# The first 512 columns of a graph kernel in blocks of 192 and 320 instead of 256 and 256, and a product cut in two stretches

## Chip, cores, metric

One core of a Trainium2 chip runs the whole kernel. The metric is the device time of one execution in microseconds (us); TensorE is the matmul engine (PE in the profile), VectorE is DVE, ScalarE is ACT, GpSimd is POOL, and SyncE (SP) issues the big loads.

## What is computed

x has 5120 rows of 64 features and adj is a 5120 x 5120 matrix of fp32, 105 MB. Cut to what matters:

```
e   = x + par * (diag * x) @ W           # W, diag, par: one set for the first 2048 rows, one for the rest
h   = adj @ (adj.T @ e)
g   = layernorm(h) * gamma + beta
out = layernorm(x + g + x)
```

Each column block of adj is needed twice: as adj.T @ e, which gives the rows of y = adj.T @ e that belong to these columns, and as adj block @ y. So the matrix is read once, in column blocks.

## The kernel before

The columns of adj are cut into blocks, `WIDTH`: before, 256, 256 and then nine of 512. Each block comes in ten loads (`s` = 0 to 9) of 4 x 128 rows each, issued by SP at L317; a piece of one load is one row's part in the block, `WIDTH` fp32 numbers. The on-chip ring has two halves of 512 columns: blocks 0 and 1 share the first, block 2 takes the second, block 3 the first again, and so on.

*Multiply* (`multiply(b, s)`, L737; `behind` calls it for some loads). For one load TensorE does 8 matmuls, the weights being 128 x 64 of e_all and the moving side a panel of half the block's width. The two halves of the block go to the two halves of the array and to 2 x 64 rows of one bank. A fp32 matmul is two records in the trace, so a load is 16 records. Records of 128 columns belong to blocks 0 and 1, of 256 columns to the others.

*Turning y* (`turn_y`, L579). When the last load is multiplied, DVE transposes y in squares of 32, and ACT (`copy_y`, L408) and for the first three blocks DVE too (L587) copy it to the four groups of 32 partitions, `y_rep`, one half of the block after the other. The product of a block starts when the first half is there.

*Slots* (`turn(b, k)`, L569). For the product adj has to stand transposed. DVE transposes 64 columns of half of the rows in one instruction, into a *slot*. A block has `2 * SA[b]` slots, `SA` being its width over 64, the first `SA` for the first half of the rows (chunk 0) and the others for chunk 1. The buffer `turned` holds four slots (`R = 4`), so slot n waits until TensorE has used slot n - 4. All slots are numbered through, `FIRST[b]` being the first of block b. `y_after` says ahead of which slot DVE turns which block's y.

*Product* (`product(b, k0, k1)`, L782). A slot is 16 matmuls, 32 records, of 32 x 64 weights and 320 columns, in which four row groups and two column groups of the array work side by side. Results stay in four banks over a chunk; then ACT moves them (`move_sums`, L415 for block 0, L421 for the others) and GpSimd adds them up (L357). The first product slot of a chunk waits until the sums before it are out of the banks.

The order on every engine is written out by hand. TensorE's is a list of `behind` and `product` calls; the embedding e of x runs ahead of it in five batches (L713, L723 on TensorE, L533 and L538 on DVE), and loads of block 0 are multiplied between the batches. SP waits ahead of block 3's loads for all slots of blocks 0 and 1 (`t_ready`, L303).

Of the kernel before, what the change touches and what calls it, by code (L numbers as in the profile page):

```python
# [15 lines left out]
def gnn_layer(nc, x, adj, weights, diags, vectors, constants, n_users, out):  # L16
# [10 lines left out]
    N, D = x.shape  # L27
    NT = N // P
    SUP = 4
    NS = NT // SUP  # L30
    W = 512
    WIDTH = [W // 2, W // 2] + [W] * (N // W - 1)
    NB = len(WIDTH)
    BATCH = 8
    NBATCH = NT // BATCH
    PA = NT // 2
    PW = PA // 2 * Q
    GA = 2
    SLOT = GA * PA * Q
    SA = [w // (GA * Q) for w in WIDTH]  # L40
    FIRST = [2 * sum(SA[:b]) for b in range(NB + 1)]
    HALF = [0] + [b % 2 for b in range(NB - 1)]
    AT = [0, W // 2] + [0] * (NB - 2)
    COLUMN = [sum(WIDTH[:b]) for b in range(NB)]
    R = 4
    LAST, PREV = NB - 1, NB - 2
# [3 lines left out]
    OWN = 8  # L50
    NU = n_users // P
    UB = n_users // (P * SUP)
    assert D == 64 and PA % SUP == 0 and NU % BATCH == 0 and R <= SA[0] and SA[PREV] == SA[LAST] == 8 and PREV % 2 != LAST % 2

    with ExitStack() as ctx:  # L55
        def sb(name, shape):
# [51 lines left out]
        def rows_of(ap, k):  # L108

            t, n = NORM[k]  # L110
            return ap[:, t * D:(t + n) * D]

        def panels_of(ap, k):
            t, n = NORM[k]
            return ap[:, t:t + n]
# [23 lines left out]
        def ss_ps(k):  # L139
            at = 512 * (4, 6)[k % 2] + max(512, NORM[k][1] * D)  # L140
            return psum[:, at:at + NORM[k][1]]
# [68 lines left out]
        def panels(b):  # L210
            half = ring[:, HALF[b] * NT * W:(HALF[b] + 1) * NT * W].rearrange("p (t c) -> p t c", t=NT)
            return half[:, :, AT[b]:AT[b] + WIDTH[b]]

# [7 lines left out]
        def number(b, k):  # L221

            if b < PREV or k < SA[PREV] and b == PREV:
                return FIRST[b] + k
            n = FREE
            for of, k0, k1 in LATE:
                if of == b and k0 <= k < k1:
                    return n + k - k0
                n += k1 - k0
# [13 lines left out]
        def y_of(b, c, dh):  # L243

            q = 2 * c + dh
            return y_own[Q * q:Q * (q + 1), 0:WIDTH[b] // 2].rearrange("p (m d) -> p m d", d=Q)

        def y_to(b, c, dh, g):
            by_part = y_rep[b % 2][:, 0:2 * WIDTH[b]].rearrange("p (c m h d) -> p c h m d", c=2, h=2, d=Q)
            return by_part[Q * g:Q * (g + 1), c, dh]  # L250

        def sums_of(chunk, g):

            return h_sums[:, 4 * PW * chunk:4 * PW * (chunk + 1)].rearrange("p (t g i) -> p g t i", g=4, i=Q)[:, g]

        def moved(b, chunk):

            return 8 * (b - 1) + 4 * chunk if b < LAST else 8 * (PREV - 1) + 4

        def sums_in(b, chunk, g):  # L260
            return h_ps(b, chunk)[g][:, 0:PW].rearrange("p (t i) -> p t i", i=Q)
# [11 lines left out]
        def load_w(engine, h):  # L273
            engine.dma_start(w_block(h), weights.rearrange("(g d) c -> d g c", g=2)).then_inc(w_in, 16)
# [106 lines left out]
        @block.scalar  # L381
        def _(act):
            act.dma_start(const_sb, constants).then_inc(const_in, 16)
            load_w(act, 0)
            act.dma_start(vec_row, vectors).then_inc(vec_in, 16)
            act.dma_start(diag_sb.rearrange("s (a c) -> s a c", a=2),
                          diags.rearrange("(s a) c -> s a c", a=2)).then_inc(diag_in, 16)


            act.wait_ge(w_zeroed, 1)  # L390
            nc.scalar.activation(stat[:, 3:4], eps, ACT.Sqrt)

            for k in range(NBATCH):
                act.wait_ge(x_turned, k + 1)
                if k >= 2:
                    act.wait_ge(xw_ready, k - 1)
                nc.scalar.copy(xt_sb[k % 2], xt_ps[k % 2][:, :]).then_inc(xt_ready, 1)  # L397

            def copy_y(b, *halves):
                act.wait_ge(y_turned, b + 1)  # L400
                if b >= 2:

                    act.wait_ge(t_used, FIRST[b - 1])
                for c in halves or range(2):

                    for dh in range(1 if b < 3 else 2):
                        for g in range(4):
                            last = nc.scalar.copy(y_to(b, c, dh, g), y_of(b, c, dh))  # L408
                    last.then_inc(y_ready_a, 1)

            def move_sums(b, chunk):
                act.wait_ge(t_used, number(b, SA[b] * (chunk + 1) - 1) + 1)
                for g in range(4):
                    if b == 0:
                        nc.scalar.copy(sums_of(chunk, g), sums_in(b, chunk, g)).then_inc(h_out, 1)  # L415
                    else:
                        n = moved(b, chunk) + g
                        if n >= 2:

                            act.wait_ge(h_added, n - 1)  # L420
                        nc.scalar.copy(h_new[n % 2][:, :].rearrange("p (t i) -> p t i", i=Q), sums_in(b, chunk, g)).then_inc(h_moved, 1)  # L421

            copy_y(0)
            move_sums(0, 0)

            move_sums(0, 1)
            copy_y(1)
            move_sums(1, 0)

            copy_y(2, 0)  # L430
            move_sums(1, 1)
            copy_y(2, 1)

            move_sums(2, 0)
            move_sums(2, 1)
            copy_y(3)
            for b in range(3, NB):
                move_sums(b, 0)
                if b < LAST:
                    copy_y(b + 1)  # L440
                if b < PREV:
                    move_sums(b, 1)

            def square_h(k):
                if k == 0:

                    act.wait_ge(t_used, FREE + 16)
                if k == 0:
                    act.wait_ge(h_added, moved(LAST, 0) + 4)
                if k >= 2:  # L450
                    act.wait_ge(h_last, k - 1)
                nc.scalar.activation(rows_of(sq_all, k), rows_of(h_sums, k), ACT.Square, scale=D ** -0.5).then_inc(sq_ready, 1)

            def root_h(k):
                act.wait_ge(ss_ready, k + 1)
                nc.scalar.activation(panels_of(sd, k), ss_ps(k), ACT.Sqrt, bias=eps).then_inc(sd_ready, 1)

            def root_z(k):
                act.wait_ge(ss2_ready[k], 1)
                nc.scalar.activation(panels_of(sd2, k), panels_of(ss2, k), ACT.Sqrt, bias=eps).then_inc(sd2_ready[k], 1)  # L460

            def square_z(k):
                act.wait_ge(z_ready[k], 1)
                nc.scalar.activation(rows_of(sq_all, k), rows_of(x_all, k), ACT.Square, scale=D ** -0.5).then_inc(sq2_ready[k], 1)

            square_h(0)
            square_h(1)
            root_h(0)
            root_h(1)
            square_z(0)  # L470
            square_z(1)
            root_z(0)
            root_z(1)
            square_h(2)
            square_h(3)
            root_h(2)
            root_h(3)
            square_z(2)
            square_z(3)
            root_z(2)  # L480
            root_z(3)

        @block.vector
        def _(dve):
# [128 lines left out]
            y_after = {R - 1: 0, FIRST[1] + R: 1, FIRST[2] + 2: 2}  # L613
# [1 line left out]
                y_after[FIRST[b - 1] + SA[b - 1] + R] = b  # L615

            y_after[FREE + 8] = LAST
            y_after[FIRST[3] + R] = 3
            for b in range(NB):
                for k in range(2 * SA[b] if b < PREV else SA[b] if b == PREV else 0):  # L620
                    if number(b, k) in y_after:
# [71 lines left out]
        def _(pe):  # L693
# [63 lines left out]
            def product(b, k0, k1):  # L757

                for k in range(k0, k1):
                    multiply_slot(b, k)  # L760
# [49 lines left out]
            def behind(b, *loads):  # L810
                for s in loads:
                    multiply(b, s)
# [27 lines left out]


            behind(1, 0)
            product(0, 0, 4)
            behind(1, 1, 2, 3)
            product(0, 4, 8)
            behind(1, 4, 5, 6, 7, 8, 9)
            behind(2, 0)
            product(1, 0, 4)
            behind(2, 1, 2, 3, 4, 5)
            product(1, 4, 6)  # L850
            behind(2, 6, 7, 8, 9)
            product(1, 6, 8)
            behind(3, 0, 1)
            product(2, 0, 4)
            behind(3, 2, 3)
            product(2, 4, 8)
            behind(3, 4, 5, 6)
            product(2, 8, 16)
            behind(3, 7, 8, 9)
            behind(4, 0, 1, 2, 3, 4)  # L860
            for b in range(3, LAST):
                product(b, 0, 8)
# [59 lines left out]
```

## Time and profile before

| | |
|---|---|
| median of 3 runs | 398.61 us (398.02 to 398.92) |
| profiled execution, its time | 397.75 us |
| its span, first to last instruction | 395.9 us |
| TensorE busy | 379.6 us (96%) |
| VectorE busy | 269.4 us (68%) |
| ScalarE, GpSimd busy | 103.3 us, 86.6 us |
| granted TensorE clock, mean | 0.993 |
| HBM read | 106.35 MB |

The page gives each engine's busy time, then the span in 40 slices of 9.9 us. The timeline lists an engine's instructions merged into groups, each with its start, its length, its count and in brackets the idle time ahead of it and what ended that.

### The profile page before, as it was taken

The page shows a single profiled execution, that of the slowest core. Times are in us where ns is not written, and L with a number is a line of the kernel's source. Part 1 is how long each engine was busy: PE and PEld are TensorE (multiplying, and loading weights), DVE is VectorE, ACT ScalarE, POOL GpSimd, SP SyncE. Part 2 cuts the span into 40 slices and gives each one's busy share as a digit, 9 for nine tenths or more (in the row PEclk, how much of TensorE's full clock was granted, in tenths as well). Part 3 has the DMA queues.
Part 4 walks back from the last instruction along what each step waited for, and adds up shares of the span by engine and source line. Part 5 has one row for each costly group of instructions (what it writes and reads, how often), then busy time and mean ns, then how long its engine had stood idle before and what let it go on. Part 6 is the DMA issues. An engine that isn't in the chain of part 4 may idle for free.

```text
span 395.9 us, 15179 instructions
## 1 busy us (share of the span) xinstructions
PE 379.6 (96%) x7046; PEld 253.4 (64%) x7046; DVE 269.4 (68%) x277; ACT 103.3 (26%) x255; POOL 86.6 (22%) x100
## 2 busy tenths in 40 slices
PE   7989999999999999999999999999999999999990
PEld 6867766656566666666666666666666666666770
DVE  6888452765808494857749394956758493999874
ACT  3121310401160260152026013401610260152232
POOL 2300030303391320304030320403040231302022
PEclk9999999999999999999999999999999999999997
DMA  7999999999992988989797888989897988300011
GB/s 238 351 348 356 385 386 384 386 387 386 385 378 72 346 275 306 307 274 341 269 327 275 298 281 310 313 258 312 285 330 259 342 282 290 108 3 3 3 68 66
DMA packets 61300, 108.63 MB, mean 274 GB/s; under 512 B 2219, under 2 KB 15148, under 8 KB 61238
## 3 DMA queue, kind: packets, MB, share of 16 engines
q1 hardware_dynamic: 60928, 107.52, 78.3%
q8 instruction: 55, 0.90, 0.9%
q10 hardware_dynamic: 310, 0.15, 0.1%
q14 instruction: 7, 0.06, 0.0%
HBM read 106.35 MB, written 1.31 MB: 272 GB/s over the span
## 4 chain that ended last, share of the span: by engine, by line
PE 85%; DVE 5%; SPq 3%; DMA 2%; issue 2%; ACT 1%; POOLq 0%; POOL 0%; DVEq 0%
PE psum L782 42%; PE psum L737 40%; DVE ring L569 3%; SPq L317 2%; DMA ring<-in_adj_dram 2%; PE psum L799 1%; DVE turned L569 1%; ACT y_rep L408 1%; PE psum L807 1%; SPq L287 1%; POOLq L55 0%; POOL x_all L374 0%; DVE x_all L642 0%; DVE turned L636 0%; DVE h_sums L677 0%
## 5 line engine op out<-in xcount | busy, mean ns | idle before, releaser
L569 DVE STREAM_TRANSPOSE turned<-ring 128x1280 f32<-128x1280 f32 x140 | 198.3, 1478 | 67.5 <-PE psum L782 66.9
L737 PE MATMUL psum<-ring,e_all 128*64 128x256 f32 (+1 forms) x1760 | 179.4, 361 | 3.2 <-DMA ring<-in_adj_dram 1.2
L782 PE MATMUL psum<-turned,y_rep 32*64 32x320 f32 x4480 | 159.3, 430 | 1.4 <-issue 1.2
L737 PEld LDWEIGHTS psum<-ring,e_all 128*64 128x64 f32 x1760 | 119.4, 137 | 64.0 <-issue 13.1
L782 PEld LDWEIGHTS psum<-turned,y_rep 32*64 32x64 f32 x4480 | 99.9, 132 | 56.5 <-issue 10.3
L357 POOL TENSOR_TENSOR h_sums<-h_new,h_sums 128x320 f32<-128x320 f32 x72 | 60.3, 871 | 273.0 <-ACT h_new L421 273.0
L408 ACT COPY y_rep<-y_own 32x256 f32<-32x256 f32 (+1 forms) x152 | 59.5, 391 | 82.4 <-DVE y_own L579 80.6
L421 ACT COPY h_new<-psum 128x320 f32<-128x320 f32 x72 | 28.9, 428 | 165.9 <-PE psum L782 146.9
L579 DVE STREAM_TRANSPOSE y_own<-psum 128x256 f32<-128x256 f32 (+1 forms) x11 | 4.6, 423 | 43.8 <-PE psum L737 43.8
L569 DVE STREAM_TRANSPOSE ring<-ring 128x1280 f32<-128x1280 f32 x20 | 28.1, 1475 | 0.1
L782 PE MATMUL psum<-ring,y_rep 32*64 32x320 f32 x640 | 22.8, 430 | 0.1
L782 PEld LDWEIGHTS psum<-ring,y_rep 32*64 32x64 f32 x640 | 13.9, 132 | 7.5 <-ACT y_rep L408 0.7
L374 POOL TENSOR_TENSOR x_all<-x_all,y_rep 128x512 f32<-128x512 f32 (+2 forms) x4 | 4.7, 1169 | 21.5 <-DVE y_rep L650 21.5
L332 POOL TENSOR_TENSOR e_all<-x_all,stat 128x512 f32<-128x512 f32 x5 | 5.2, 1043 | 11.7 <-DVE stat L500 11.6
L341 POOL TENSOR_TENSOR x_all<-x_all,vec_sb 128x512 f32<-128x512 f32 x5 | 6.2, 1276 | 0.0
L587 DVE COPY y_rep<-y_own 32x128 f32<-32x128 f32 (+1 forms) x24 | 5.8, 241 | 0.4
L799 PE MATMUL psum<-gc,h_sums 128*128 128x128 f32 x40 | 5.5, 284 | 0.5 <-DVE h_sums L677 0.5
L799 PEld LDWEIGHTS psum<-gc,h_sums 128*128 128x128 f32 x40 | 4.8, 191 | 1.6 <-issue 1.6
L723 PE MATMUL psum<-ring 128*128 128x128 f32 x40 | 5.5, 285 | 0.2 <-DVE ring L513 0.2
L723 PEld LDWEIGHTS psum<-ring 128*128 128x128 f32 x40 | 4.8, 191 | 0.9 <-issue 0.5
L415 ACT COPY h_sums<-psum 128x320 f32<-128x320 f32 x8 | 2.8, 440 | 9.6 <-PE psum L782 9.6
L397 ACT COPY ring<-psum 128x512 f32<-128x512 f32 x5 | 2.9, 586 | 8.9 <-PE psum L713 8.9
(56 smaller groups left out, 79.4 us busy)
## 6 DMA issues: line engine op xcount, KB each, us to landing
ring<-in_adj_dram SPq DMA_DIRECT2D x90, 1024.0 KB, 6.5
ring<-in_adj_dram SPq DMA_DIRECT2D x20, 512.0 KB, 9.0
x_all<-in_x_dram SPq DMA_DIRECT2D x5, 256.0 KB, 4.7
out_dram<-x_all SPq DMA_DIRECT2D x2, 384.0 KB, 2.5
out_dram<-x_all SPq DMA_DIRECT2D x2, 256.0 KB, 2.1
ring<-in_constants_dram ACTq DMA_DIRECT2D x1, 96.0 KB, 3.3
ring<-in_weights_dram ACTq DMA_DIRECT2D x1, 32.0 KB, 3.0
ring<-in_weights_dram SPq DMA_DIRECT2D x1, 32.0 KB, 4.1
```

Source lines behind the costliest of these rows:

```text
L317: sp.dma_start(panels(b)[:, SUP * s:SUP * (s + 1)], adj_rows[s, :, :, COLUMN[b]:COLUMN[b] + WIDTH[b]]).then_inc(a_in[HALF[b]][s] if b else ...
L332: nc.gpsimd.tensor_tensor(e_k, by_panel(x_batch(k)), on_rows(x_sum[k % 2]), ALU.add).then_inc(x_centred, 1)
L341: nc.gpsimd.tensor_tensor(by_panel(x_batch(k)), by_panel(x_batch(k)), on_panels(beta_sb, BATCH), ALU.add).then_inc(x2_ready, 1)
L357: nc.gpsimd.tensor_tensor(to, h_new[n % 2][:, :].rearrange("p (t i) -> p t i", i=Q), to, ALU.add).then_inc(h_added, 1)
L408: last = nc.scalar.copy(y_to(b, c, dh, g), y_of(b, c, dh))
L421: nc.scalar.copy(h_new[n % 2][:, :].rearrange("p (t i) -> p t i", i=Q), sums_in(b, chunk, g)).then_inc(h_moved, 1)
L569: nc.vector.transpose(slot(n).rearrange("p (m t i) -> p t m i", i=Q, m=GA), of.rearrange("p t (m j) -> p t m j", j=Q)).then_inc(t_ready, 1)
L587: last = nc.vector.tensor_copy(y_to(b, c, 1, g), y_of(b, c, 1))
L723: mm = pe.matmul(xw_ps[k % 2][:, at], xt_sb[k % 2][:, at], w2[:, g * P:(g + 1) * P], start=True, stop=True)
L737: mm = pe.matmul(y_ps(b)[D * c:D * (c + 1), 0:cols], e_all[:, t * D:(t + 1) * D], panels(b)[:, t, cols * c:cols * (c + 1)], start=(t == 0) ...
L782: mm = pe.matmul(h_ps(b, chunk)[g][D * h:D * (h + 1), 0:PW], y_rep[b % 2][rows, m * D:(m + 1) * D], by_half[rows, i, h], start=(m == 0 and ...
L799: mm = pe.matmul(g_ps(k)[:, i * P:(i + 1) * P], h_sums[:, at:at + P], gc2[:, :], start=True, stop=True)
```

## The change

Blocks 0 and 1 are 192 and 320 columns wide instead of 256 and 256. Block 0 then has 6 slots instead of 8 and block 1 has 10; TensorE's calls are cut anew for them. In block 2 the second chunk's product is done in two stretches of four slots, and block 3's last three loads are multiplied between them instead of behind them. For this DVE turns block 3's y ahead of that block's first slot (it was its fifth), and ACT copies it between moving block 2's first and second sums.

```
-    WIDTH = [W // 2, W // 2] + [W] * (N // W - 1)
+    WIDTH = [3 * W // 8, 5 * W // 8] + [W] * (N // W - 1)
...
-    AT = [0, W // 2] + [0] * (NB - 2)
+    AT = [0, 3 * W // 8] + [0] * (NB - 2)
...
-    assert D == 64 and PA % SUP == 0 and NU % BATCH == 0 and R <= SA[0] and SA[PREV] == SA[LAST] == 8 and PREV % 2 != LAST % 2
+    assert D == 64 and PA % SUP == 0 and NU % BATCH == 0 and R <= 2 * SA[0] and SA[PREV] == SA[LAST] == 8 and PREV % 2 != LAST % 2
...
             copy_y(2, 1)
-
-            move_sums(2, 0)
-            move_sums(2, 1)
-            copy_y(3)
-            for b in range(3, NB):
+            for b in range(2, NB):
                 move_sums(b, 0)
                 if b < LAST:
                     copy_y(b + 1)
...
-            y_after[FIRST[3] + R] = 3
+            y_after[FIRST[3]] = 3
...
             behind(1, 0)
-            product(0, 0, 4)
+            product(0, 0, 3)
             behind(1, 1, 2, 3)
-            product(0, 4, 8)
+            product(0, 3, 6)
             behind(1, 4, 5, 6, 7, 8, 9)
             behind(2, 0)
-            product(1, 0, 4)
+            product(1, 0, 5)
             behind(2, 1, 2, 3, 4, 5)
-            product(1, 4, 6)
+            product(1, 5, 8)
             behind(2, 6, 7, 8, 9)
-            product(1, 6, 8)
+            product(1, 8, 10)
             behind(3, 0, 1)
             product(2, 0, 4)
             behind(3, 2, 3)
             product(2, 4, 8)
             behind(3, 4, 5, 6)
-            product(2, 8, 16)
+            product(2, 8, 12)
             behind(3, 7, 8, 9)
+            product(2, 12, 16)
             behind(4, 0, 1, 2, 3, 4)
```

How TensorE's matmuls stand one behind the other, from the end of block 0's multiply to the first product of block 1. A row is a run of equal matmul calls (two records each in the trace); L737 is the multiply and L782 the product before. Before:

```order
L737 MATMUL psum<-ring,e_all 64x128 x56
L782 MATMUL psum<-turned,y_rep 64x320 x64
L737 MATMUL psum<-ring,e_all 64x128 x24
L782 MATMUL psum<-turned,y_rep 64x320 x64
L737 MATMUL psum<-ring,e_all 64x128 x48
L737 MATMUL psum<-ring,e_all 64x256 x8
L782 MATMUL psum<-turned,y_rep 64x320 x64
```

The same place after the change, where the lines are L733 for the multiply and L778 for the product:

```order
L733 MATMUL psum<-ring,e_all 64x96 x48
L733 MATMUL psum<-ring,e_all 64x160 x8
L778 MATMUL psum<-turned,y_rep 64x320 x48
L733 MATMUL psum<-ring,e_all 64x160 x24
L778 MATMUL psum<-turned,y_rep 64x320 x48
L733 MATMUL psum<-ring,e_all 64x160 x48
L733 MATMUL psum<-ring,e_all 64x256 x8
L778 MATMUL psum<-turned,y_rep 64x320 x80
```

Block 0's product is 2 x 48 calls instead of 2 x 64, and the first product of block 1, behind the same 8 calls of block 2, has 80 instead of 64.

TensorE again, at the second chunk of block 2. Before:

```order
L782 MATMUL psum<-turned,y_rep 64x320 x64
L737 MATMUL psum<-ring,e_all 64x256 x24
L782 MATMUL psum<-turned,y_rep 64x320 x128
L737 MATMUL psum<-ring,e_all 64x256 x64
L782 MATMUL psum<-turned,y_rep 64x320 x128
```

After:

```order
L778 MATMUL psum<-turned,y_rep 64x320 x64
L733 MATMUL psum<-ring,e_all 64x256 x24
L778 MATMUL psum<-turned,y_rep 64x320 x64
L733 MATMUL psum<-ring,e_all 64x256 x24
L778 MATMUL psum<-turned,y_rep 64x320 x64
L733 MATMUL psum<-ring,e_all 64x256 x40
L778 MATMUL psum<-turned,y_rep 64x320 x128
```

24 of the 64 multiply calls moved into the middle of the product.

VectorE from its first slots on (L569 is a slot, L579 turns y, L587 copies it; `y_own` 128x96 is y of a block of 192 columns). Before:

```order
L569 STREAM_TRANSPOSE turned<-ring 128x20x2x32 x3
L579 STREAM_TRANSPOSE y_own<-psum 128x128
L587 COPY y_rep<-y_own 32x4x32 x8
L569 STREAM_TRANSPOSE turned<-ring 128x20x2x32 x9
```

After (L565, L575 and L583 are the same three lines):

```order
L565 STREAM_TRANSPOSE turned<-ring 128x20x2x32 x3
L575 STREAM_TRANSPOSE y_own<-psum 128x96
L583 COPY y_rep<-y_own 32x3x32 x8
L565 STREAM_TRANSPOSE turned<-ring 128x20x2x32 x7
```

Three slots stand ahead of block 0's y in both.

## Rows read from the trace of the kernel before

**Rows 1.** Page: TensorE's busy time, GB/s in 40 slices, the instruction queue.

```profile
PE 379.6 (96%) x7046; PEld 253.4 (64%) x7046; DVE 269.4 (68%) x277; ACT 103.3 (26%) x255; POOL 86.6 (22%) x100
...
GB/s 238 351 348 356 385 386 384 386 387 386 385 378 72 346 275 306 307 274 341 269 327 275 298 281 310 313 258 312 285 330 259 342 282 290 108 3 3 3 68 66
...
q8 instruction: 55, 0.90, 0.9%
```

**Rows 2.** Waits of TensorE: us in total, times, longest us.

```profile
PE psum L737 <- DMA ring<-in_adj_dram: 1.2, 3, 0.4
PE psum L737 <- DVE e_all L538: 1.2, 1, 1.2
```

**Rows 3.** Timeline, all engines, 18 to 28 us: start, us, instructions, idle before.

```profile
18.69 3.71 PE L737 MATMUL psum<-ring,e_all 128*64 128x128 f32 x64
18.80 0.69 DVE L533 TENSOR_TENSOR ring<-psum,row_scale 128x512 f32<-128x512 f32 x1 [0.92 <-PE psum L723]
...
20.13 4.29 DVE L569 STREAM_TRANSPOSE turned<-ring 128x1280 f32<-128x1280 f32 x3
...
24.31 1.09 PE L737 MATMUL psum<-ring,e_all 128*64 128x128 f32 x16 [0.41 <-DMA ring<-in_adj_dram]
25.45 0.32 DVE L579 STREAM_TRANSPOSE y_own<-psum 128x128 f32<-128x128 f32 x1 [1.03 <-PE psum L737]
...
25.78 1.09 PE L737 MATMUL psum<-ring,e_all 128*64 128x128 f32 x16 [0.37 <-DMA ring<-in_adj_dram]
25.81 2.46 ACT L408 COPY y_rep<-y_own 32x128 f32<-32x128 f32 x8 [9.41 <-DVE y_own L579]
...
27.08 4.57 PE L782 MATMUL psum<-turned,y_rep 32*64 32x320 f32 x128 [0.20 <-ACT y_rep L408]
```

**Rows 4.** Timeline of TensorE, 34 to 128 us.

```profile
34.35 4.86 PE L782 MATMUL psum<-turned,y_rep 32*64 32x320 f32 x128
39.13 2.18 PE L737 MATMUL psum<-ring,e_all 128*64 128x128 f32 x34
42.19 5.38 PE L737 MATMUL psum<-ring,e_all 128*64 128x128 f32 x78 [0.88 <-issue]
47.50 4.57 PE L782 MATMUL psum<-turned,y_rep 32*64 32x320 f32 x128
52.00 8.85 PE L737 MATMUL psum<-ring,e_all 128*64 128x256 f32 x80
...
72.52 3.67 PE L737 MATMUL psum<-ring,e_all 128*64 128x256 f32 x32
76.12 5.05 PE L782 MATMUL psum<-turned,y_rep 32*64 32x320 f32 x128
...
94.53 6.16 PE L782 MATMUL psum<-turned,y_rep 32*64 32x320 f32 x173
101.56 3.44 PE L782 MATMUL psum<-turned,y_rep 32*64 32x320 f32 x83 [0.86 <-issue]
104.93 14.03 PE L737 MATMUL psum<-ring,e_all 128*64 128x256 f32 x128
118.89 8.87 PE L782 MATMUL psum<-turned,y_rep 32*64 32x320 f32 x256
```

**Rows 5.** The chain that ended last, at 207 us.

```profile
206.88 5.54 PE psum L782 x151
...
212.78 4.00 PE psum L782 x105
```

**Rows 6.** Page, DMA issues: count, KB each, us from issue to landing.

```profile
ring<-in_adj_dram SPq DMA_DIRECT2D x90, 1024.0 KB, 6.5
```

**Rows 7.** Timelines of VectorE, ScalarE and GpSimd at three places.

```profile
49.04 5.69 DVE L569 STREAM_TRANSPOSE turned<-ring 128x1280 f32<-128x1280 f32 x4 [0.95 <-PE psum L782]
...
110.86 6.62 ACT L408 COPY y_rep<-y_own 32x256 f32<-32x256 f32 x16 [3.16 <-DVE y_own L579]
...
128.37 3.35 POOL L357 TENSOR_TENSOR h_sums<-h_new,h_sums 128x320 f32<-128x320 f32 x4 [8.35 <-ACT h_new L421]
```

## The prediction

> **What bounds the kernel now.** I read the page first. TensorE is busy 96% of the span, and the 16 DMA engines move about 350 GB/s, then 385 GB/s, until slice 12 and much less after it [rows 1]. So the kernel is bound by TensorE, and a change can win only where TensorE stands idle or runs its records slower than elsewhere. The waits of TensorE come next: what it waits for in DMA, in e_all and in the copies of y is 2.6 us in all, and all of it falls ahead of the first product [rows 2, 3]. Then I read TensorE's timeline as a list of sections (multiply sections at L737, product sections at L782) and looked for sections that take longer than others with the same count. A product of 128 records takes 4.57 us at 47.50, one of 256 takes 8.87 us at 118.89. Against these, four places take too long: 4.86 us at 34.35 (0.3 over), the multiply from 39.13 to 47.50 (8.37 us, where 96 records at 0.0546, 16 at 0.108 and 0.3 for the switch make 7.3; 1.07 over), 5.05 us at 76.12 (0.5 over), and the product of 256 records from 94.53 to 104.93, 10.40 us where the regular one has 8.80 (1.60 over) [rows 4]. The reader is to see "issue" behind the idle time of two of them: no semaphore holds TensorE there.
>
> **What these 3.4 us are.** The instruction queue carried 55 packets and 0.90 MB, 16.4 KB each; TensorE has 7046 matmuls and as many weight loads, so a packet holds 14092/55 = 256 of its instructions, or 128 matmul records [rows 1]. From the record after the gap at 42.19 to the gap at 100.7 I count the sections: 78, 128 and on to the 173 at 94.53, 1019 records, which with some ten separate waits is 8 packets. From 101.56 to the gap at 212.4 (83, 128, five pairs of 256 and 80, 151) it is 2042 records, 16 packets [rows 4, 5]. Gaps a whole number of packets apart are waits for code. How long does a packet take, from the moment TensorE enters the one before it? Count 128 records back from each gap: 35.6 to 42.19 is 6.6 us, 96.0 to 101.56 is 5.6, 207.7 to 212.78 is 5.1. A product uses up 128 records in 4.3 us, so it can outrun its code; a multiply of 256 columns takes 14.0 us for 128 records and can't. The Trainium skill ("Runtime: NRT & Kernel Launch", Instruction fetch mechanics) has blocks of this size and says that crossing one is mostly hidden. By that rule the fetch would cost nothing in either kernel; the trace disagrees here, with 1.07 and 1.60 us at two crossings.
>
> **First part: blocks of 192 and 320 columns.** The cost of a multiply record: 16 records of 128 columns take 1.09 us and 64 take 3.71, so 0.0546 us for each more [rows 3]; of 256 columns 80 take 8.85 and 128 take 14.03, 0.108 each [rows 4]. On that line 96 columns cost 0.0413 and 160 cost 0.0679. No row shows 96. The bounds are 0.0413 (cost follows columns) and 0.0546 (it doesn't fall below what 128 cost); I take the first, since the two known points lie close to a line through zero. The Trainium skill ("TensorE: Matmul & The Clock Gate", LDWEIGHTS) gives columns over 1.2 in ns, 53 ns for 64 columns, which would bind only if the two halves of the weights were loaded one after the other (an estimate from that page: 107 ns for a pair of records, against 83 by columns). No row here settles which.
>
> The work of both blocks together is the same; what matters is when it falls. *Ahead of the first product:* the four loads of block 0 that are multiplied between the embeddings are 64 records, 0.85 us less. DVE sat idle 0.92 us at 18.80 for the last embedding, so that op, the transposes at 20.13 and their end at 24.42 come 0.85 earlier: 23.57 [rows 3]. Loads: pieces of 1 KB move at 348 GB/s and of 2 KB at 385 [rows 1], 2.94 and 5.32 ns, so 0.56 ns fixed and 2.38 per KB; 768 bytes cost 2.35 ns, 1280 bytes 3.53. Block 0 has 5120 pieces: 12.0 us instead of 15.1, and its last load, which let TensorE go at 24.31, comes at 21.3. TensorE starts the rest of block 0 at 17.84 and needs 96 x 0.0413 = 4.0; with the last load it is done at 22.0. So y of block 0, which DVE waited for until 25.45, now waits for DVE: three transposes still stand ahead of it, until 23.57. Before, 1.63 us passed from 25.45 to the first product at 27.08; the transpose of y and four of ACT's eight copies (2.46 us for eight) shrink by 0.15. The first product starts at 23.57 + 0.03 + 1.48 = 25.1, 2.0 earlier. Load 0 of block 1 (at 23.1, 1.1 us of multiply) is hidden ahead of it. *Behind it* nine loads of block 1 are 144 records x 0.0133 = 1.9 us dearer. Two product slots move from ahead of y of block 1 to behind it, at no cost. At block 1's y, DVE was ready for its copies just as TensorE ran out of cover at 47.50; copies of 160 columns add 0.03 + 4 x 0.03, so 0.14, and the second half of block 0's y is now needed one slot earlier, 0.05. Sum: -2.0 + 1.9 + 0.2 = **+0.1**. The idle time was there for a DVE that is still there.
>
> Block 1's last transpose, which lets SP issue block 3's loads, was done at 54.7 [rows 7]; slot 15 now needs the slot behind the next five loads of block 2. Counting on from 25.1 gives 62.4. Its first load takes 6.5 us and is wanted at 72.5 [rows 4, 6]. Cost nothing; block 2's loads cover it. If that cover fails, TensorE waits at 72.5 and 74.
>
> **Second part: block 2's second chunk in two stretches.** TensorE switches once more from product to multiply and back. Two products of 128 cost 9.0 where one of 256 costs 8.8, and a multiply of 48 and one of 80 cost some 0.16 more than one of 128: **+0.36** [rows 4]. y of block 3 is turned some 5 us earlier, but nothing waited for it. On ACT the 16 copies of it (6.6 us [rows 7]) now stand ahead of the moving of block 2's second sums, for which block 3's first product waits. From y done to that product there are 4.5 (half product) + 8.8 (five loads) = 13.3 us; copies and transpose take 7.1, so 6 are left for four moves. GpSimd's two passes over x_all come behind those and start some 6 to 7 us later; ahead of the sums after them GpSimd sat idle for 8.35 us [rows 7]. Cost nothing.
>
> **Code fetch after both parts.** The packet borders stay at the same record counts, the work under them changes. The packet before the gap at 41.3 held 94 product and 34 multiply records, 5.3 us; it will hold 30 and 98 of 160 columns, 7.7 us: over the 6.6 of the slowest fetch, so that 1.07 goes. The next one gets 14 multiply and 114 product records, 5.6 us: it may lose 0 to 1.3. The one before the gap at 100.7, all product, will hold a multiply of 48 and last 8.2: the 1.60 goes. But the next is then all product, 4.5 us, and the DMA engines are still full: it may lose 0.6 to 2.1. So 2.67 goes and 0.6 to 3.4 comes: between **-2.1 and +0.7**. I take -0.7, the middle, since the three fetches I know (6.6, 5.6, 5.1) spread as widely as this.
>
> **Sum.** The profiled execution took 397.75 us, 0.86 under the median of 398.61. 397.75 + 0.1 + 0.36 - 0.7 = 397.5, which beside the median is **398.4**.
>
> **Rivals.**
> *Fetch losses only change places* (15%): the same 3.4 us stands elsewhere. +0.46 alone, 399.1. For it: after the change two packets are again short. By the skill's rule of hidden crossings the sum would be the same.
> *Fetch losses go and none comes* (12%): -2.67 + 0.46, 396.4. For it: packets of 4.3 us from 118.89 on lose nothing [rows 4], and the DMA engines may be lucky. Against it: at 76.12 such a packet lost 0.5 under full load.
> *96 columns cost as much as 128* (10%): the embeddings and DVE's transposes don't come earlier, the first product is at 25.9 instead of 25.1: +0.85, 399.3.
> *The small pieces land no faster* (8%), my case for slower: if 768 bytes cost what 1024 cost, block 0's last load stays at 24.31, block 1's first comes at 26.1 and is multiplied by 27.3. It decides from the point where y of block 0 is later than 23.57, that is, when the last load is over 1.6 us later than 21.3. Price 2.2 us: 400.6. Against it: the two rates lie well on fixed plus bytes.
> *Block 3's loads late* (5%): from where its second load lands past 74; each us costs one, 400 or more.
> *My forecast* (50%): 397.5 to 399.1 of its own.
>
> **Numbers.** About 0.2% (0.8 us) is what a measurement here can tell from no change. A third of my own case lies under 397.8, all of the lucky fetch does, half of the 96-column case and both load cases lie over 399.4. So faster 0.30, same 0.48, slower 0.22. The range, 396.6 to 400.0, takes in both ends of the fetch term and the 96-column bound and leaves out most of the case of small pieces.
>
> **What would show it.** Right: DVE's first three slot transposes end near 23.6 and y of block 0 is turned at once, without a wait; first product near 25.1; the second multiply of block 1 without a gap near 40; the start of block 3's multiply near 72.5 less what fetch gave back; 48 + 80 multiply records around a product of 128. Wrong: TensorE waiting for DMA at block 1's first loads; 16 records of 96 columns taking near 1.09 us (the step on cost by columns); a gap of over 1 us with "issue" inside block 1's first product or the second stretch (the step on fetch).

## The result and the profile after

The change makes the kernel faster: 395.92 us (median of 5 runs, 394.88 to 397.27) against 398.56 for the kernel before on the same chip, a ratio of 0.9939 (95% interval [0.9922, 0.9957]). Two later timings of the changed kernel, unaltered, on other chips gave 396.83 us, 0.9964 [0.9951, 0.9977], and 396.24 us, 0.9948 [0.9928, 0.9967]. By these three ratios it gains 0.36% to 0.61%, about 1.4 to 2.4 us. The prediction said 398.4 us, range 396.6 to 400.0: it was wrong, and the time came out nearest to its rival "fetch losses go and none comes" (396.4). Of the two later medians one, 396.83, lies just inside that range; all three are far from 398.4.

The page of the changed kernel: TensorE's busy time, GB/s in 40 slices, the instruction queue.

```profile
PE 380.8 (97%) x7046; PEld 253.9 (64%) x7046; DVE 270.0 (69%) x277; ACT 103.2 (26%) x255; POOL 86.6 (22%) x100
...
GB/s 233 331 362 367 386 386 385 386 386 387 384 384 153 333 280 271 326 288 331 245 342 275 311 272 288 325 274 320 265 325 276 345 268 286 106 3 3 3 68 67
...
q8 instruction: 55, 0.90, 0.9%
```

As many records and as many code packets as in [rows 1], TensorE busy 1.2 us longer in a span 1.8 us shorter (394.1 us). Slice 2 carries 331 and slices 3 and 4 carry 362 and 367 GB/s, where pieces of 1 KB carried about 350: 768 bytes move more slowly and 1280 faster. The last of block 0's loads lets TensorE go well before DVE is ready for y, as the prediction had it.

TensorE's timeline after the change, 11 to 126 us (L733 is the multiply, L778 the product; start, us, instructions, in brackets the idle time ahead).

```profile
11.08 0.88 PE L733 MATMUL psum<-ring,e_all 128*64 128x96 f32 x16
...
18.32 4.18 PE L733 MATMUL psum<-ring,e_all 128*64 128x96 f32 x96
23.08 1.31 PE L733 MATMUL psum<-ring,e_all 128*64 128x160 f32 x16 [0.59 <-DMA ring<-in_adj_dram]
25.41 3.54 PE L778 MATMUL psum<-turned,y_rep 32*64 32x320 f32 x96 [1.02 <-ACT y_rep L408]
28.88 3.48 PE L733 MATMUL psum<-ring,e_all 128*64 128x160 f32 x48
32.29 3.49 PE L778 MATMUL psum<-turned,y_rep 32*64 32x320 f32 x96
35.71 8.77 PE L733 MATMUL psum<-ring,e_all 128*64 128x160 f32 x112
44.41 5.64 PE L778 MATMUL psum<-turned,y_rep 32*64 32x320 f32 x160
...
71.58 3.67 PE L733 MATMUL psum<-ring,e_all 128*64 128x256 f32 x32
75.18 5.03 PE L778 MATMUL psum<-turned,y_rep 32*64 32x320 f32 x128
...
93.56 4.56 PE L778 MATMUL psum<-turned,y_rep 32*64 32x320 f32 x128
98.06 5.40 PE L733 MATMUL psum<-ring,e_all 128*64 128x256 f32 x48
103.39 4.56 PE L778 MATMUL psum<-turned,y_rep 32*64 32x320 f32 x128
107.88 8.85 PE L733 MATMUL psum<-ring,e_all 128*64 128x256 f32 x80
116.66 9.08 PE L778 MATMUL psum<-turned,y_rep 32*64 32x320 f32 x256
```

Read it against [rows 3, 4]. The gap at 41.31 is gone, and so are the 0.3 us at 34.35 (0.1 in the traces of e2, e3 and e8, which have the same code up to there) and the gap at 100.70: the two stretches of the second chunk take 4.56 us each, what a product of 128 records takes undisturbed. The 0.5 us at 76.12 is still there (5.03 at 75.18). Neither of the two packets that the prediction feared shows a loss.

VectorE and ScalarE around y of block 0, after the change.

```profile
19.76 4.29 DVE L565 STREAM_TRANSPOSE turned<-ring 128x1280 f32<-128x1280 f32 x3
23.97 0.24 DVE L575 STREAM_TRANSPOSE y_own<-psum 128x96 f32<-128x96 f32 x1
...
24.24 2.24 ACT L408 COPY y_rep<-y_own 32x96 f32<-32x96 f32 x8 [7.79 <-DVE y_own L575]
```

DVE turns y right behind its three slots, without a wait; in [rows 3] it waited 1.03 us for it.

**Where the 1.8 us of span come from.** Five points at which both kernels have done the same work:

| point | before | after | difference |
|---|---|---|---|
| first product | 27.08 | 25.41 | -1.67 |
| block 3's multiply goes on behind the last of block 1's product | 72.52 | 71.58 | -0.94 |
| second chunk of block 2 | 94.53 | 93.56 | -0.97 |
| block 3's product | 118.89 | 116.66 | -2.23 |
| end of the span | 395.9 | 394.1 | -1.8 |

From the first row to the second, 1.36 us of code losses go (0.29 and 1.07), block 1's dearer records cost 1.9 and a wait 0.2: -1.67 - 1.36 + 1.9 + 0.2 = -0.93. The second stretch then gives 1.26. Some 0.4 us goes again later: the products of 256 records at 116.66, 169.63 and 312.07 take 9.08, 9.12 and 9.09 us where before each takes 8.87 (0.7 lost in all), and 0.3 comes back at 210.65 and 258.78, where before loses more.

### The profile page after: what moved, and what is told of

Read it like the earlier page. It is cut to its first block, busy times and chain, and to the rows that moved or that the text cites. A ratio compares the mean times of both kernels' runs of the same rounds, so it can differ in the third digit from the quotient of the medians.

```text
span 394.1 us, 15178 instructions
## 1 busy us (share of the span) xinstructions
PE 380.8 (97%) x7046; PEld 253.9 (64%) x7046; DVE 270.0 (69%) x277; ACT 103.2 (26%) x255; POOL 86.6 (22%) x100
## 3 DMA queue, kind: packets, MB, share of 16 engines
HBM read 106.35 MB, written 1.31 MB: 273 GB/s over the span
## 4 chain that ended last, share of the span: by engine, by line
PE 81%; SPq 7%; DVE 5%; DMA 3%; ACT 1%; issue 1%; POOLq 0%; POOL 0%; DVEq 0%
PE psum L778 41%; PE psum L733 38%; SPq L317 6%; DMA ring<-in_adj_dram 3%; DVE ring L565 3%; PE psum L795 1%; DVE turned L565 1%; PE psum L803 1%; ACT y_rep L408 1%; SPq L287 1%; POOLq L55 0%; POOL x_all L374 0%; DVE x_all L638 0%; DVE turned L632 0%; DVE h_sums L673 0%
## 5 line engine op out<-in xcount | busy, mean ns | idle before, releaser
L565 DVE STREAM_TRANSPOSE turned<-ring 128x1280 f32<-128x1280 f32 x140 | 198.4, 1478 | 66.4 <-PE psum L778 65.9
L733 PE MATMUL psum<-ring,e_all 128*64 128x256 f32 (+2 forms) x1760 | 179.0, 361 | 0.7 <-DMA ring<-in_adj_dram 0.6
L778 PE MATMUL psum<-turned,y_rep 32*64 32x320 f32 x4480 | 159.1, 430 | 1.3 <-ACT y_rep L408 1.0
L733 PEld LDWEIGHTS psum<-ring,e_all 128*64 128x64 f32 x1760 | 118.9, 137 | 61.6 <-issue 11.4
L778 PEld LDWEIGHTS psum<-turned,y_rep 32*64 32x64 f32 x4480 | 98.7, 132 | 57.2 <-issue 8.8
L408 ACT COPY y_rep<-y_own 32x256 f32<-32x256 f32 (+2 forms) x152 | 59.4, 391 | 91.7 <-DVE y_own L575 89.9
L575 DVE STREAM_TRANSPOSE y_own<-psum 128x256 f32<-128x256 f32 (+2 forms) x11 | 4.6, 418 | 42.5 <-PE psum L733 42.5
L565 DVE STREAM_TRANSPOSE ring<-ring 128x1280 f32<-128x1280 f32 x20 | 28.1, 1473 | 0.1
L778 PE MATMUL psum<-ring,y_rep 32*64 32x320 f32 x640 | 22.8, 430 | 0.1
L778 PEld LDWEIGHTS psum<-ring,y_rep 32*64 32x64 f32 x640 | 14.0, 132 | 7.4 <-ACT y_rep L408 0.7
L583 DVE COPY y_rep<-y_own 32x96 f32<-32x96 f32 (+2 forms) x24 | 6.7, 280 | 0.4
L719 PE MATMUL psum<-ring 128*128 128x128 f32 x40 | 6.5, 321 | 0.0
L719 PEld LDWEIGHTS psum<-ring 128*128 128x128 f32 x40 | 6.0, 232 | 0.4
L346 POOL TENSOR_TENSOR x_all<-x_all,stat 128x512 f32<-128x512 f32 x5 | 5.2, 1044 | 0.0
```

The lines of the kernel that those rows point to most:

```text
L565: nc.vector.transpose(slot(n).rearrange("p (m t i) -> p t m i", i=Q, m=GA), of.rearrange("p t (m j) -> p t m j", j=Q)).then_inc(t_ready, 1)
L583: last = nc.vector.tensor_copy(y_to(b, c, 1, g), y_of(b, c, 1))
L719: mm = pe.matmul(xw_ps[k % 2][:, at], xt_sb[k % 2][:, at], w2[:, g * P:(g + 1) * P], start=True, stop=True)
L733: mm = pe.matmul(y_ps(b)[D * c:D * (c + 1), 0:cols], e_all[:, t * D:(t + 1) * D], panels(b)[:, t, cols * c:cols * (c + 1)], start=(t == 0) ...
L778: mm = pe.matmul(h_ps(b, chunk)[g][D * h:D * (h + 1), 0:PW], y_rep[b % 2][rows, m * D:(m + 1) * D], by_half[rows, i, h], start=(m == 0 and ...
```

## Experiments

The kernel before ran beside every kernel here: 398.52 us with the first four, 398.37 with the next four, 398.44 with the last four. Ratios are against it. Theory 1 in the expectations is the theory that the losses are waits for code whose size hangs on what TensorE does in the packet and on the DMA load; the rivals are named in each.

**Each part alone.** `e1` has the widths and the calls that go with them, and block 2's second chunk in one stretch:

```diff
-    WIDTH = [W // 2, W // 2] + [W] * (N // W - 1)
+    WIDTH = [3 * W // 8, 5 * W // 8] + [W] * (N // W - 1)
...
```

> Only the blocks of 192 and 320; block 2's second chunk is one product of 256 records again, and block 3's y is turned and copied where it was before. Theory 1 (TensorE outruns its code in long product runs while the DMA engines are full): the gap near 41 us stays away and block 3's multiply starts near 71.6 us as in the changed kernel (72.5 before), but the product of 256 records near 93.6 takes 10.2 to 10.5 us again instead of 8.8. In all about 0.9 us faster than before, 397.7. Theory 2 (the gain is the first product's earlier start behind a smaller first block): nearly all of the 2.6 us stays, 396.0.

Measured 397.41 us (396.77 to 400.49, 12 runs), ratio 0.9983 [0.9966, 1.0001]. Timeline of TensorE, widths only:

```profile
35.19 6.74 PE L736 MATMUL psum<-ring,e_all 128*64 128x160 f32 x96
42.93 1.95 PE L736 MATMUL psum<-ring,e_all 128*64 128x256 f32 x16 [1.00 <-DMA ring<-in_adj_dram]
...
93.94 6.16 PE L781 MATMUL psum<-turned,y_rep 32*64 32x320 f32 x173
100.98 3.44 PE L781 MATMUL psum<-turned,y_rep 32*64 32x320 f32 x83 [0.88 <-issue]
```

The code gap near 40 is gone with the widths alone, but TensorE now runs into block 2's first load and waits 1.00 us for it. The gap behind record 173 stays, as it should.

`e2` is the second part alone, and `e8` of that only TensorE's order, with y's turn and ScalarE's order as before. The diff of e8, which e2 has too:

```diff
-            product(2, 8, 16)
+            product(2, 8, 12)
             behind(3, 7, 8, 9)
+            product(2, 12, 16)
```

> Blocks of 256 and 256; only block 2's second chunk in two stretches, with block 3's y turned and copied earlier. Theory 1: the gap of 1 us near 41 stays, the second gap goes, product, multiply, product, multiply in that place take 23.2 us instead of 24.4, in all 1.3 us faster than before, 397.3. Theory 2: nothing is left of the gain and the added switch costs 0.36, 398.9.

> The kernel before with only TensorE's order of the second part: block 2's second chunk in two stretches, block 3's y turned ahead of slot 36 and copied behind both moves of sums as before. Theory 1: the whole gain of the second part is in TensorE's order, so the same time as with the second part whole, 397.1 us. If the earlier turning of y was what gained: 398.5 or a little more.

Measured: e2 397.07 us (396.76 to 397.43, 6 runs), 0.9962 [0.9948, 0.9976]; e8 397.19 us (396.48 to 398.15, 10 runs), 0.9969 [0.9957, 0.9982]. In both the stretches take 4.56 us each and the gap near 41 stays. So the second part's gain is TensorE's order; what the earlier y and the moved copies give or cost is too small to be seen between these two.

**Do the gaps follow the code's position?** `e7` is the kernel before with 80 waits, always met, ahead of TensorE's first embedding (its expectation counts them as 40 instructions):

```diff
+            for i in range(80):
+                pe.wait_ge(zeros_made, 1)
```

> The kernel before with 40 more instructions on TensorE that only wait for a semaphore long set, ahead of the first embedding, and nothing else. They take 1 to 2 us at most of their own. Theory 1: all borders of the code packets come 20 matmul records earlier in the work, so the gap near 41 us stands behind 14 records of that multiply instead of 34 and is longer (the packet before it holds 114 product records, 4.8 us, instead of 94), by about 0.5 us; the gap near 101 us stands behind 153 product records of that product instead of 173. If the gaps belong to the work (a load, a bank, a slot), they stay behind the same records.

Measured 398.75 us (397.48 to 399.86, 10 runs), 1.0009 [0.9997, 1.0021]. Timeline of TensorE, code shifted:

```profile
40.48 1.09 PE L737 MATMUL psum<-ring,e_all 128*64 128x128 f32 x14
42.56 6.47 PE L737 MATMUL psum<-ring,e_all 128*64 128x128 f32 x98 [0.99 <-issue]
...
95.50 5.61 PE L782 MATMUL psum<-turned,y_rep 32*64 32x320 f32 x153
101.72 4.00 PE L782 MATMUL psum<-turned,y_rep 32*64 32x320 f32 x103 [0.60 <-issue]
```

The first gap moves from behind 34 records to behind 14, the second from behind 173 to behind 153: 20 records, or 40 instructions, earlier, at the same work and the same loads. This shows that they are set by the position in the code. The size was foreseen less well: 0.5 us more was expected at the first gap, and it is 0.1 more there and 0.2 more in the product ahead of it; the second gap is 0.26 shorter. And the product at 77.58, whose packet border now lies some 20 records ahead of it, takes 4.56 us where the same product takes 5.05 before.

**Does the DMA load matter?** `e3` is the kernel before with SyncE held ahead of block 4's first load until 12 of block 2's slots are used, so that the DMA engines run empty where the gap at 100.70 was:

```diff
+                    if (b, s) == (4, 0):
+                        sp.wait_ge(t_used, FIRST[2] + 12)
```

> The kernel before with one more wait on SP: block 4's first load is not issued until block 2's slot 12 is used (about 99 us), so the DMA engines run dry from about 95 to 101 us. TensorE's order is untouched. Theory 1, in the form that the code packet comes late because the DMA engines are full: the product of 256 records at 94.5 takes 8.8 to 9.1 us instead of 10.4, block 4's loads still land ahead of use, 1.3 us faster than before, 397.3. If the gap has nothing to do with the DMA engines: 10.4 us stays and the time is 398.6, or more where block 4's loads are late.

Measured 400.04 us (399.46 to 400.96, 6 runs), 1.0038 [1.0025, 1.0052]. Timeline of TensorE, loads held:

```profile
94.63 8.87 PE L784 MATMUL psum<-turned,y_rep 32*64 32x320 f32 x256
103.43 10.58 PE L739 MATMUL psum<-ring,e_all 128*64 128x256 f32 x96
...
116.94 1.95 PE L739 MATMUL psum<-ring,e_all 128*64 128x256 f32 x16 [0.76 <-DMA ring<-in_adj_dram]
118.82 6.16 PE L784 MATMUL psum<-turned,y_rep 32*64 32x320 f32 x172
125.80 0.53 PE L784 MATMUL psum<-turned,y_rep 32*64 32x320 f32 x8 [0.81 <-issue]
```

With the engines empty the same 256 records, with the same packet border in them, take 8.87 us: nothing is lost. My price for the whole kernel was wrong: the held loads come late (waits for DMA at 114 and 116.9, so that block 3's product starts at 118.82, no earlier than before) and, still streaming at full rate under the next product, bring a gap of 0.81 us where before had none (1.55 lost). Another 1.4 us goes from 155 to 183 us, which no run explains. The product behaved as Theory 1 said, the time was missed by 2.7 us.

**Where must the border fall?** Three kernels change only where the second chunk is cut: `e4` cuts it behind slot 10, `e10` behind slot 11, `e9` behind slot 14 (the changed kernel: 12). The diff of the first; the other two have 11 and 14 in its place:

```diff
-            product(2, 8, 12)
+            product(2, 8, 10)
             behind(3, 7, 8, 9)
-            product(2, 12, 16)
+            product(2, 10, 16)
```

> The changed kernel with the second chunk cut behind slot 10 instead of 12: 64 product records, the three loads, 192 product records. The number of switches is the same. Theory 1: a border of the code packets falls some 60 records into the second stretch and the packet behind it is all product, so 1.0 to 1.6 us are lost there with issue as the reason, 397.0 to 397.5. If any cut does (a product of 256 records is too long for the ring of four slots, or a switch in itself helps): the same as the changed kernel, 395.9.

> The changed kernel cut behind slot 11: 96 product records, the loads, 160 product records. The border falls 29 records (1.0 us) into the second stretch. If a packet's fetch starts earlier the more of a multiply TensorE's sequencer has ahead of it when it comes to the border (1.4 us after the border where that is at a multiply's end, 3.0 us where it is 61 records into a product, as the traces of the changed kernel and of the cut at 10 have it), the loss is between theirs: 0 to 0.6 us, the time 396.3 to 397.2. If only the count of product records between two borders matters, 128 of 128 here: 1.3 us, 397.8.

> The changed kernel with the second chunk cut behind slot 14: 192 product records, the three loads, 64 product records. Theory 1: a packet border lies 45 records into the first stretch and the next one 173 records in, with nothing but product between, so a gap with issue of about 0.9 us (1.3 to 1.6 us lost in all) stands behind record 173 as in the kernel before, and the time is 398.0 to 398.4. If a cut anywhere helps: that of the changed kernel, 396 to 396.8.

Timelines of TensorE, cut at 10, at 11 and at 14:

```profile
100.96 6.70 PE L778 MATMUL psum<-turned,y_rep 32*64 32x320 f32 x189
108.36 0.75 PE L778 MATMUL psum<-turned,y_rep 32*64 32x320 f32 x3 [0.69 <-issue]
```

```profile
102.31 5.62 PE L778 MATMUL psum<-turned,y_rep 32*64 32x320 f32 x157
108.61 0.75 PE L778 MATMUL psum<-turned,y_rep 32*64 32x320 f32 x3 [0.68 <-issue]
```

```profile
94.02 6.16 PE L778 MATMUL psum<-turned,y_rep 32*64 32x320 f32 x173
101.34 1.29 PE L778 MATMUL psum<-turned,y_rep 32*64 32x320 f32 x19 [1.15 <-issue]
```

| cut | us | ratio | border lies | lost there |
|---|---|---|---|---|
| 10 | 398.22 | 0.9990 [0.9978, 1.0002] | 61 records inside a product | 1.4 |
| 11 | 397.45 | 0.9972 [0.9958, 0.9985] | 29 records inside a product | 1.4 |
| 12 | 395.92, 396.83, 396.24 | 0.9939, 0.9964, 0.9948 | 3 records ahead of a product's start | 0 to 0.15 |
| 14 | 397.76 | 0.9974 [0.9961, 0.9987] | 45 records inside a product, as before | 1.9 |

The border's place is the gap's place less 128 records: 189 - 128 = 61, 157 - 128 = 29, 173 - 128 = 45. Counted from the start of the chunk, the border of the cuts at 10 and 11 is the same one, behind 173 records (64 + 48 + 61, and 96 + 48 + 29). With the cut at 12 these are 128 product and 45 multiply records, so it lies 3 records ahead of the second stretch. The loss is the time from the product's start to the next multiply, less a product's 0.0345 us a record and its 0.03: 8.08 - 6.65 at 10, 6.98 - 5.55 at 11 and 8.54 - 6.65 at 14. I had expected at 11 that the lead would shrink gradually and 0 to 0.6 us be lost; it loses as much as at 10. The whole time at the cut at 10 was missed by 0.7 us (397.5 at most was expected); in its trace the product behind, at 117.83, takes 9.56 us instead of 8.87. So far it looks as if all hangs on whether the border is crossed before the product starts, but no cut lies between 3 records ahead and 29 inside.

**When does the packet come?** The DMA packets in short windows show it. First the changed kernel, 103.1 to 104.8 us (its border is at 103.39 - 3 x 0.108 = 103.07), then the cut at 10, the same window (its border at 100.96 + 61 x 0.0345 = 103.07 too); the second window has no packet of the instruction queue.

```profile
q1 hardware_dynamic: 326, 0.65, 104.3%
q8 instruction: 1, 0.02, 4.1%
```

```profile
DMA packets 323, 0.65 MB, mean 382 GB/s; under 512 B 6, under 2 KB 6, under 8 KB 323
## 3 DMA queue, kind: packets, MB, share of 16 engines
q1 hardware_dynamic: 323, 0.65, 103.8%
```

The kernel before, with its border at 94.53 + 45 x 0.0345 = 96.1: no code packet between 96.1 and 99.1, one between 99.1 and 101.6, all at 383 to 387 GB/s. With loads held, between 96.1 and 98.3:

```profile
DMA packets 1, 0.02 MB, mean 7 GB/s; under 512 B 0, under 2 KB 0, under 8 KB 0
...
q8 instruction: 1, 0.02, 2.7%
```

In that window's plot of 40 steps, this packet lies in the ninth, at 96.5; the border is at 94.63 + 45 x 0.0345 = 96.2. Windows of 0.1 us and less give the start of each packet's transfer. Borders by record counts, us behind the border at which the transfer starts, and what the work up to the end of the next 128 records loses:

| run, border | where it lies | starts behind it | lost |
|---|---|---|---|
| before, 35.6 | inside a product | 4.1 | 1.1 |
| before, 96.1 | inside a product | 3.1 | 1.6 |
| e9, 95.6 | inside a product | 3.3 | 1.9 |
| e4, 103.1 and e10, 103.3 | inside a product | 2.8 | 1.4 |
| e3, 120.3 | inside a product, 386 GB/s | 2.9 | 1.55 |
| before, 120.4 | the same product, 189 GB/s | 0.2 | 0 |
| e3, 96.2 | inside a product, DMA engines empty | 0.4 | 0 |
| after, 95.1 | inside a product, multiply of 48 behind it | 3.1 | 0 |
| after, 103.1 | 3 records ahead of a product | 1.4 | 0 |
| e5, 103.1 and e12, 104.1 | the same | 1.7 | 0.15 |

Where TensorE stood still for a packet, its next record started 2.3 to 2.6 us behind the start of the transfer (99.16 to 101.56, 105.90 to 108.36). So a crossing costs nothing if the transfer's start and some 2.5 us behind it fit into the time of 128 records: 1.4 + 2.5 is under the 4.4 us of 128 product records, 2.8 + 2.5 is over it. The bytes move in 1.0 to 1.1 us in each case; what differs is how late they start.

**Repeats, and y of block 0 earlier.** `e5` and `e12` are the changed kernel again. `e6` and `e11` are both one further edit, to take away the 1 us that TensorE waits at the first product for the copies of y: y of block 0 is turned behind two slots instead of three.

```diff
-            y_after = {R - 1: 0, FIRST[1] + R: 1, FIRST[2] + 2: 2}
+            y_after = {R - 2: 0, FIRST[1] + R: 1, FIRST[2] + 2: 2}
```

> The changed kernel as it is, beside the runs of this call. Near 395.9 us if the first timing holds. Its trace should show again a wait for block 2's first load just ahead of block 1's first product (near 42.5 us) and no gap with issue near 41 or 100 us; the two losses gone are what the forecast had, no new one is what it did not have.

> The changed kernel, but DVE turns block 0's y behind two slots instead of three. In the changed kernel DVE is still in its third slot when block 0's multiply is done. Theory 1 (with the fetch loss of block 1 gone, TensorE meets the loads there): the first product starts about 1 us earlier, near 24.4, but block 2's first load lands at 42.5 to 42.9 as before, TensorE waits 1 us longer for it, and the time is unchanged within 0.3 us. If DVE is the bound of the first part alone: 1.0 us faster than the changed kernel.

> The changed kernel a third time, as what the other three of this call are to be read against: 0.36 to 0.61% faster than the kernel before, 396.0 to 396.9.

> Block 0's y behind two slots instead of three, once more with more rounds, beside the changed kernel on one chip. Its first trace had the first product 0.4 us earlier and the wait for block 2's first load 0.35 us longer, so the same time as the changed kernel within 0.3 us, if that trace tells all. If the 0.9 us between the medians of the first call is real: 0.9 us faster.

Measured: e5 396.83 us (10 runs), 0.9964 [0.9951, 0.9977]; e6 395.97 us (9 runs), 0.9950 [0.9934, 0.9966]; e12 396.24 us (7 runs), 0.9948 [0.9928, 0.9967]; e11 396.17 us (6 runs), 0.9941 [0.9924, 0.9958]. The 0.9 us between e6 and e5 did not come again: 0.07 us between e11 and e12. e5 was expected near 395.9. TensorE's timelines show why the edit gives nothing. First the changed kernel (e12), then y earlier (e11):

```profile
25.57 3.54 PE L778 MATMUL psum<-turned,y_rep 32*64 32x320 f32 x96 [1.05 <-ACT y_rep L408]
...
43.60 1.95 PE L733 MATMUL psum<-ring,e_all 128*64 128x256 f32 x16 [0.98 <-DMA ring<-in_adj_dram]
45.48 5.64 PE L778 MATMUL psum<-turned,y_rep 32*64 32x320 f32 x160
```

```profile
24.73 3.48 PE L778 MATMUL psum<-turned,y_rep 32*64 32x320 f32 x96
...
43.55 1.95 PE L733 MATMUL psum<-ring,e_all 128*64 128x256 f32 x16 [1.40 <-DMA ring<-in_adj_dram]
45.43 5.64 PE L778 MATMUL psum<-turned,y_rep 32*64 32x320 f32 x160
```

The first product starts 0.84 us earlier, and block 2's first load lets TensorE go at the same 43.6: the time is waited there instead (42.6 in both e5 and e6). The profiled execution of e12 took 397.89 us, 1.65 above its median: up to 109 us it is 0.45 behind that of e11, and 1.0 of the rest goes in the product at 259.59, where it waits 0.79 us with "issue" and e11 has no gap. TensorE's code is the same in both, so the loss at one border can differ by a microsecond between executions. No version here beats the changed kernel beyond doubt.

## Why the prediction was wrong, step by step

**What bounds the kernel: right.** TensorE, and the over-long places were waits for code. The prediction had argued the second from counts; e7 shows it.

**Cost of a record by columns: right.** 96 records of 96 columns take 4.18 us and 16 take 0.88, so 80 more take 3.30, 0.0413 each as forecast; 160 columns take (3.48 - 1.31)/32 = 0.0678 against 0.0679. The rival with 96 columns at the price of 128 falls.

**Ahead of the first product: nearly.** DVE bounds it, without a wait for y, as forecast. It came at 25.41 instead of 25.1 (-1.67 for -2.0). In this execution 16 records of the first embedding took 3.06 us where before and e1 have 2.05, and in e1 the first product was at 24.89. TensorE waited for no load of block 0 from 18.32 on, so the small pieces landed fast enough; that rival falls too.

**Behind it: one wait missed, one term too many.** The 0.2 put down for the dearer copies of y does not show: the steps from 25.41 to 71.58 add up without it. The prediction costed block 2's first load at nothing and never looked at when it lands. With TensorE ahead of its old pace and without the code gap, it arrives there before that load does: 1.00 us in e1, 0.23 in e5, 0.98 in e12. The code gap of before had hidden this. In e1's profiled execution this wait is as long as the gap that went, and the widths alone come out at 0.9983, not clear of no change. The profiled execution of the result has about 0.2 us of it: 8.70 us from 35.71 to 44.41, where e4 takes 8.55 for the same records.

**The second part's switch: right.** 93.56 to 116.66 is 23.10 us against 24.36 before; 1.60 less of code loss leaves +0.34, forecast +0.36. ACT's, GpSimd's and y's moves cost nothing (e2 against e8), and block 3's loads are on time.

**Code fetch after both parts: this step failed.** "2.67 goes and 0.6 to 3.4 comes", taken as -0.7. What went was 2.96 (the 0.3 at 34.35 as well), and in the two packets that I thought short nothing came. The term was -2.9 up to block 3's product. My three fetch times (6.6, 5.6 and 5.1 us) were all of borders crossed inside a product, and are a start 4.1, 3.1 and 2.8 us behind the border plus some 2.5. I applied them to two borders crossed in a multiply, where the transfer started sooner. The border near 42.8, in the last load ahead of block 1's first product, had it after 2.3 us, so the code was there after 4.8 and the 128 records took 5.6; the one 3 records ahead of 103.39 had it after 1.4, so after 3.9, and they took some 4.4. By the sum with the measured terms: 397.75 - 1.67 + 1.9 + 0.2 (block 2's load) + 0.34 - 2.96 + 0.4 (what later places lose more than before) = 395.96, beside the 395.91 of the profiled execution. At 210.65 there is a gap which before had too, with 0.36 us [rows 5]; the chain of the changed kernel that ended last:

```profile
205.12 5.54 PE psum L778 x151
210.65 0.25 issue
210.90 4.00 PE psum L778 x105
```

The Trainium skill ("Runtime: NRT & Kernel Launch", Instruction fetch mechanics) says that crossing a block is mostly hidden. Here that held where the next 128 records held enough slow multiply records, or with the DMA engines empty or half busy (189 GB/s). It failed, by up to 1.9 us, for borders at or inside a product with little but product behind them while the DMA engines were busy.

**What stays open.** Why the transfer starts so much earlier for a border at a multiply's end. The place alone doesn't settle it: at the product near 76 us, whose border lies within some 2 records of its start, the transfer started 0.9 us behind the product's start in e2 and nothing was lost, and 1.7 behind it in before, with 0.5 lost, at the same code. That TensorE's sequencer runs ahead of the array in slow multiply records, so that it asks for the code earlier than the records show, fits the four cuts, but is argued only: no run measured the sequencer. Not settled either is why block 2's first load lands up to 1 us later in some executions than in others, nor how much of the gain in single runs is owed to that.

## What to carry to other kernels

In code written out in full, look for gaps with "issue" a whole number of code packets apart, and count where each packet border falls: inside fast, short instructions with the DMA engines busy it cost up to 1.9 us here, and moving a slow section so that the border falls at its end took the loss away (here 1.26 us net for one moved call). Price such a wait from the border's own surroundings and not from another one's. When a stall is removed, ask which load the engine then meets too early: part of the first part's gain went into waiting for block 2.

## What the runs showed of the hardware

- A code packet of 16.4 KB carries 256 of TensorE's instructions. At the borders inside products with loads at 330 to 390 GB/s it began to move 2.8 to 4.1 us after TensorE crossed into the packet before it, with the DMA engines empty after 0.4 us, with loads at 189 GB/s after 0.2. It moved for 1.0 to 1.1 us, and TensorE went on 2.3 to 2.6 us after it began.
- With the border 29 records inside a product the loss was as large (1.4 us) as with 61; with it 3 records ahead of the product it was 0 to 0.15 us. In the cut at 11 the DMA engines had already eased to 325 GB/s between 103.2 and 105.9 us, and still no code packet moved in that window.
- Records of 64-column weights cost by moving columns down to 96: 0.0413 us at 96, 0.0678 at 160, 0.0546 at 128 [rows 3].
- The first 16 embedding records took 2.05 us in some executions (before, e1, e6, e11) and 3.06 to 3.37 in others. In e4 and e5 (3.31 and 3.37) the granted clock from 8 to 10 us was 0.50, the 1.2 GHz level; in the changed kernel's profile and in e12 (3.06 and 3.30) it reads 1.00, and no run tells why they are slow.
